# A gate of tanh(softplus) in another form, and the token stage in two staggered halves, in a vision tower kernel

### What does this kernel compute?

```python
x = _unfold_patches(inputs)                       # 16 images x 64 patches x 256
g = _noisy_linear(x, W1_w, W1_b, W1_sw, W1_sb, eps_in1, eps_out1)
x_gate = g * jnp.tanh(jax.nn.softplus(g))
x_inner = _noisy_linear(x, W2_w, W2_b, W2_sw, W2_sb, eps_in2, eps_out2)
x = x_gate * x_inner
x = x @ W3_w.T + W3_b                             # 128 features
h = _pos_encoding(x)
...
h = h + attention(layernorm(h))                   # 8 heads of 64, relative positions
h = h + mixture_of_8_experts(layernorm(h))
h = h + softmax(X X^T) X,       X = layernorm(h)
h = h + expert_choice_mixture(layernorm(h))
```

### Which lines change?

The gate factor is written as `1 - exp(-ln(1 + u(u+2)/2))` with `u = exp(g)`, so that ScalarE uses Exp and Ln alone; the Sigmoid and the sum with the gate go, a product `(u+2)u` on VectorE and a second Exp on ScalarE come. The minus sign is carried by `minus_gate`. Each half goes through the gate by itself; the first half is embedded and normalized while the second is in its gate. The second half's embedding is in bank 4 instead of 6, the position table in bank 6 instead of 4, and the second half is turned through bank 7. The 12 dummy matmuls around the first turn go, and position matmuls stand between the transposes. The high parts of the projection weights are copied in three pieces. The explicit load of the Exp table goes.

```diff
-E_CAP = float(np.exp(40.0))
+U_MAX = float(np.exp(20.0))
+def embed_bank(c):
+    return (5, 4)[c]
@@ GpSimd
+                pool.wait_ge(S["qkv_w_hi"], n + 1)
...
-            pool.wait_ge(S["qkv_w_hi"], 1)
-            pool.wait_ge(S["mixed"], 2)
+            rstd_of(0, 0)
             low_third(0)
-            for c in range(2):
-                rstd_of(0, c)
             low_third(1)
             low_third(2)
+            rstd_of(0, 1)
@@ ScalarE
-            for c in range(2):
+            def gate_exp(c):
                 act.wait_ge(S["gate_full"], c + 1)
                 act.activation(u[:, c], bank[2 * c][:], ACT.Exp, bias=bn[:, 0:1]).then_inc(S["gate_exp"], 1)
-                act.wait_ge(S["gate_cap"], c + 1)
-                act.activation(softplus[:, c], u[:, c], ACT.Ln, bias=1.0, scale=0.5).then_inc(S["gate_log"], 1)
-            for c in range(2):
-                act.wait_ge(S["gate_sum"], c + 1)
-                act.activation(u[:, c], softplus[:, c], ACT.Sigmoid).then_inc(S["gate_sigmoid"], 1)
+            def gate_rest(c):
+                act.wait_ge(S["gate_odds"], c + 1)
+                act.activation(odds[:, c], odds[:, c], ACT.Ln, bias=1.0, scale=0.5).then_inc(S["gate_log"], 1)
+                act.wait_ge(S["gate_log"], c + 1)
+                act.activation(odds[:, c], odds[:, c], ACT.Exp, scale=-1.0).then_inc(S["gate_rest"], 1)
+            def copy_embed(c):
+                act.wait_ge(S["ln_stats"], (c + 1) * TH)
+                act.activation(h_a[:, c * TH:(c + 1) * TH].rearrange("p t x -> p (t x)"), bank[embed_bank(c)][:], ACT.Copy)\
+                    .then_inc(S["h_ready"], 1)
+            gate_exp(0)
+            gate_rest(0)
+            gate_exp(1)
+            gate_rest(1)
             act.wait_ge(S["in_qkv"], 16)
-            act.activation(qw_hi[:], qw[:], ACT.Copy).then_inc(S["qkv_w_hi"], 1)
+            for n in range(3):
+                cols = slice(n * HEADS * HD, (n + 1) * HEADS * HD)
+                act.activation(qw_hi[:, cols], qw[:, cols], ACT.Copy).then_inc(S["qkv_w_hi"], 1)
+            copy_embed(0)
...
-            for c in range(2):
-                act.wait_ge(S["ln_stats"], (c + 1) * TH)
-                act.activation(h_a[:, c * TH:(c + 1) * TH].rearrange("p t x -> p (t x)"), bank[5 + c][:], ACT.Copy)\
-                    .then_inc(S["h_ready"], 1)
-            act.preload_act_table(ACT.Exp)
             turned_hi(0, 7, slice(0, HALF))
-            copy_q(0, range(NP))
+            copy_q(0, (0,))
+            copy_embed(1)
+            copy_q(0, (1, 2, 3))
...
-            turned_hi(1, 4, slice(HALF, TOK))
+            turned_hi(1, 7, slice(HALF, TOK))
@@ TensorE
-            (gate and inner of both halves; then encode both; then embed both; then position)
+            noisy(0, 0, "gate_full")
+            noisy(0, 1, "inner_full")
+            noisy(1, 0, "gate_full")
+            encode(0)
+            embed(0)
+            noisy(1, 1, "inner_full")
+            encode(1)
+            def position(np_):
+                return mm(bank[6][:, np_ * L:(np_ + 1) * L], pw[0:FREQS, np_ * P:(np_ + 1) * P],
                           cst[0:FREQS, SINS:SINS + L], start=True, stop=True)
...
-            keep_busy(6, 7)
-            turn(0, 0, 7, xn)
-            keep_busy(6, 0)
+            for t in range(TH):
+                pe.wait_ge(S["ln_out"], t + 1)
+                last = pe.transpose(bank[7][:, t * P:(t + 1) * P], xn[:, t], ident)
+                if t == TH - 1:
+                    last.then_inc(S["turned"], 1)
+                last = position(t)
+            last.then_inc(S["emb_full"], 1)
+            embed(1)
             project(0)
-            pe.wait_ge(S["emb_ready"], 1)
-            turn(0, 1, 4, xn)
+            pe.wait_ge(S["xt_lo"], 1)
+            turn(0, 1, 7, xn)
             scores(2)
             project(1)
@@ VectorE
+            def gate_odds(c):
+                dve.wait_ge(S["gate_exp"], c + 1)
+                dve.tensor_scalar(u[:, c], u[:, c], U_MAX, None, ALU.min).then_inc(S["gate_cap"], 1)
+                dve.wait_ge(S["gate_cap"], c + 1)
+                dve.scalar_tensor_tensor(out=odds[:, c], in0=u[:, c], scalar=2.0, in1=u[:, c], op0=ALU.add, op1=ALU.mult)\
+                    .then_inc(S["gate_odds"], 1)
+            def minus_gate(c):
+                dve.wait_ge(S["noisy_b"], 2)
+                dve.wait_ge(S["gate_full"], c + 1)
+                dve.tensor_scalar(gate[:, c], bank[2 * c][:], bn[:, 0:1], -1.0, ALU.add, ALU.mult).then_inc(S["gate"], 1)
+            def mix(c):
+                dve.wait_ge(S["gate_rest"], c + 1)
+                dve.wait_ge(S["gated_inner"], c + 1)
+                dve.scalar_tensor_tensor(out=mixed[:, c], in0=odds[:, c], scalar=1.0, in1=inner[:, c],
+                                         op0=ALU.subtract, op1=ALU.mult).then_inc(S["mixed"], 1)
+            gate_odds(0)
+            minus_gate(0)
+            gated_inner(0)
+            mix(0)
+            gate_odds(1)
...
+            embed_stats(0)
+            minus_gate(1)
+            gated_inner(1)
             dve.wait_ge(S["h_ready"], 1)
             norm_apply(0, 0, embedded)
+            mix(1)
+            turned_lo(0, 7, slice(0, HALF))
+            dve.wait_ge(S["emb_full"], 1)
+            dve.tensor_copy(k_emb[:, :, B], bank[6]...).then_inc(S["emb_ready"], 1)
+            embed_stats(1)
             dve.wait_ge(S["h_ready"], 2)
-            norm_apply(0, 1, embedded, slice(0, 3))
-            turned_lo(0, 7, slice(0, HALF))
-            norm_apply(0, 1, embedded, slice(3, TH))
+            norm_apply(0, 1, embedded)
```

More of the change, by code:

```diff
@@ L66, in tower @@
              "eps_abs", "eps_sqrt", "eps_sign", "eps_root", "noise_outer", "noisy_w", "noisy_b", "pe_bias", "out_bias",
-             "gate_full", "inner_full", "gate", "gate_cap", "gate_exp", "gate_log", "gate_sum", "gate_sigmoid",
+             "gate_full", "inner_full", "gate", "gate_cap", "gate_exp", "gate_odds", "gate_log", "gate_rest",
              "gated_inner", "mixed", "embed_full", "h_ready",
@@ L136, in tower @@
             u = sb(tok, "u", 2, HALF)
-            softplus = sb(tok, "softplus", 2, HALF)
+            odds = sb(tok, "odds", 2, HALF)
             inner = sb(tok, "inner", 2, HALF)
@@ L626, in _, with noisy @@
             keep_busy(16, 7)
-            for c in range(2):
+            def noisy(c, layer, full):
                 pe.wait_ge(S["in_x0"] if c == 0 else S["in_x1"], 16)
[L630 to L634, removed]
@@ L636, in _, with encode @@
-            pe.wait_ge(S["in_consts"], 16)
-            pe.wait_ge(S["pe_bias"], 1)
-            for c in range(2):
+                pe.wait_ge(S["noisy_w"], layer + 1)
+                for kt in range(KT):
+                    last = mm(bank[2 * c + layer][:], wn[:, layer, kt], x_in[:, c, kt], start=kt == 0, stop=kt == KT - 1)
+                last.then_inc(S[full], 1)
+            def encode(c):
+                pe.wait_ge(S["in_consts"], 16)
+                pe.wait_ge(S["pe_bias"], 1)
                 for t in range(TH):
-                    mm(bank[5 + c][:, t * P:(t + 1) * P], ident, pe_b3[:], start=t == 0, stop=False)
@@ L641, in _, with embed @@
-            pe.wait_ge(S["in_small"], 16)
-            for c in range(2):
+                    mm(bank[embed_bank(c)][:, t * P:(t + 1) * P], ident, pe_b3[:], start=t == 0, stop=False)
+            def embed(c):
+                pe.wait_ge(S["in_small"], 16)
                 pe.wait_ge(S["mixed"], c + 1)
                 for t in range(TH):
-                    last = mm(bank[5 + c][:, t * P:(t + 1) * P], mixed[:, c, t * P:(t + 1) * P], sml[:, W3:W3 + X],
+                    last = mm(bank[embed_bank(c)][:, t * P:(t + 1) * P], mixed[:, c, t * P:(t + 1) * P], sml[:, W3:W3 + X],
@@ L646, in _ @@
                               start=False, stop=t == TH - 1)
                 last.then_inc(S["embed_full"], 1)
-            pe.wait_ge(S["in_pos"], 16)
-            for np_ in range(NP):
-                last = mm(bank[4][:, np_ * L:(np_ + 1) * L], pw[0:FREQS, np_ * P:(np_ + 1) * P],
+            noisy(0, 0, "gate_full")
[5 more added lines that the diff above has]
+            encode(1)
@@ L652, in _ @@
+            def position(np_):
+                return mm(bank[6][:, np_ * L:(np_ + 1) * L], pw[0:FREQS, np_ * P:(np_ + 1) * P],
                           cst[0:FREQS, SINS:SINS + L], start=True, stop=True)
-            last.then_inc(S["emb_full"], 1)
             def project(c):
@@ L677, in qkv_bank_free @@
                 if n < 12:
-                    if n in (4, 5):
-                        pe.wait_ge(S["h_ready"], n - 3)
-                        pe.wait_ge(S["ln_out"], (n - 3) * TH)
+                    if n == 4:
+                        pe.wait_ge(S["h_ready"], 1)
+                        pe.wait_ge(S["ln_out"], TH)
+                    if n == 5:
+                        pe.wait_ge(S["emb_ready"], 1)
                     if n >= 6:
@@ L684, in qkv_bank_free @@
```

(53 more changed lines are left out.)

### Where does the old version spend its time?

One profiled execution on the slowest core, in us unless ns is written; L12 is line 12 of the kernel. 1 busy time (PEld: TensorE's weight loads), 2 busy tenths in 40 slices (PEclk: granted clock), 3 DMA queues, 4 the chain that ended last, 5 costly groups with the idle time before them and its releaser, 6 DMA issues.

```text
span 222.1 us, 4280 instructions
## 1 busy us (share of the span) xinstructions
PE 201.3 (91%) x1499; PEld 155.3 (70%) x1505; DVE 157.1 (71%) x363; ACT 132.0 (59%) x233; POOL 78.4 (35%) x76
## 2 busy tenths in 40 slices
PE   7797999998647999999999999999999897689993
PEld 3256686866646888788888888888888562379973
DVE  4377573587898679978777777777786849984323
ACT  5157657887646589676767676767664233454520
POOL 0005981025246010854444444443433303470000
PEclk9999999999999999999999999999999999999999
DMA  5999505866780000061413141511110000000003
GB/s 174 315 358 263 245 0 122 174 134 128 160 215 24 3 0 0 10 189 56 135 46 146 51 138 43 146 44 53 38 58 0 0 3 1 0 3 0 0 0 94
DMA packets 28065, 19.83 MB, mean 89 GB/s; under 512 B 23696, under 2 KB 25040, under 8 KB 27920
## 3 DMA queue, kind: packets, MB, share of 16 engines
q1 hardware_dynamic: 28048, 19.61, 31.7%
HBM read 15.90 MB, written 3.70 MB: 88 GB/s over the span
## 4 chain that ended last, share of the span: by engine, by line
PE 72%; DVE 14%; DMA 5%; ACT 3%; issue 2%; POOL 2%; SPq 1%; DVEq 0%; ACTq 0%
PE banks L609 18%; PE banks L610 17%; PE banks L611 17%; PE banks L950 3%; PE banks L719 3%; DMA x_in<-x_cols 3%; PE banks L633 3%; DMA rel_sb<-rel_dram 2%; PE banks L972 2%; PE banks L770 2%; PE banks L617 2%; DVE xn L1071 1%; DVE onehot L1328 1%; DVE stats L1057 1%; PE banks L623 1%
## 5 line engine op out<-in xcount | busy, mean ns | idle before, releaser
L510 ACT ACTIVATE banks<-banks,b 128x512 f32<-128x512 f32 x64 | 40.3, 662 | 16.4 <-PE banks L611 13.9
L1173 DVE TENSOR_TENSOR hid_lo<-banks,hid_hi 128x512 fp32r<-128x512 f32 x64 | 40.9, 681 | 0.0
L1182 DVE CAST hid_hi<-banks 128x512 fp32r<-128x512 f32 x32 | 21.9, 686 | 14.3 <-ACT banks L510 14.3
L325 POOL TENSOR_TENSOR w_lo<-raw,w_hi 128x1024 fp32r<-128x1024 f32 x8 | 19.2, 2400 | 24.8 <-ACT w_hi L521 23.9
L343 POOL TENSOR_TENSOR acc<-acc,scaled 128x512 f32<-128x512 f32 x15 | 19.5, 1297 | 18.4 <-DVE scaled L1222 18.2
L609 PE MATMUL banks<-xt_hi,w_hi 128*128 128x512 f32 x64 | 25.8, 403 | 0.0
L611 PE MATMUL banks<-xt_hi,w_lo 128*128 128x512 f32 x64 | 25.4, 397 | 0.0
L610 PE MATMUL banks<-xt_lo,w_hi 128*128 128x512 f32 x64 | 25.4, 397 | 0.0
L610 PE MATMUL banks<-hid_lo,w_hi 128*128 128x512 f32 x64 | 25.2, 394 | 0.0
L609 PE MATMUL banks<-hid_hi,w_hi 128*128 128x512 f32 x64 | 25.1, 393 | 0.0
L611 PE MATMUL banks<-hid_hi,w_lo 128*128 128x512 f32 x64 | 24.9, 389 | 0.0
(11 more groups left out here) (201 smaller groups left out, 417.6 us busy)
## 6 DMA issues: line engine op xcount, KB each, us to landing
raw<-moe SPq DMA_DIRECT2D x8, 512.0 KB, 5.2
comb_bc<-comb_dram SPq DMA_DIRECT2D x8, 512.0 KB, 4.2
m<-moe SPq DMA_DIRECT2D x1, 2060.0 KB, 8.7
rel_dram<-pos_sb SPq DMA_DIRECT2D x8, 256.0 KB, 3.4
rel_sb<-rel_dram SPq DMA_DIRECT2D x16, 128.0 KB, 3.7
x_in<-x_cols SPq DMA_DIRECT2D x2, 512.0 KB, 6.6
rel_dram<-pads SPq DMA_DIRECT2D x4, 256.0 KB, 6.8
qw<-qkv_w SPq DMA_DIRECT2D x1, 768.0 KB, 9.0
```

What stands on the lines that cost most here:

```text
L325: pool.tensor_tensor(w_lo[j][:], raw[j][:], w_hi[j][:].bitcast(F32), ALU.subtract)\
L510: act.activation(bank[ft][:], bank[ft][:], ACT.Silu, bias=b1[j][:, ft:ft + 1]).then_inc(S["silu"], 1)
L1173: dve.tensor_tensor(hid_lo[:, c, ft], bank[ft][:], hid_hi[:, c, ft].bitcast(F32), ALU.subtract)\
L1182: dve.tensor_copy(hid_hi[:, c, 2 * pair + 1], bank[2 * pair + 1][:]).then_inc(S["h_hi"], 1)
```

### How fast was the old version?

| | |
|---|---|
| median of 3 runs | 223.07 us |
| the profiled execution's own time | 224.9 us |
| its span, first to last instruction | 222.1 us |
| TensorE busy | 201.3 us (91%) |
| VectorE / ScalarE / GpSimd busy | 157.1 / 132.0 / 78.4 us |
| granted TensorE clock, all 40 slices | 0.9 or more |
| min of `u` (L1041) / Ln (L408) / sum (L1047) / inner (L1036), one each | 0.43 / 0.63 / 0.69 / 0.75 us |
| copy of a half of `h_a` (L453) / `xt_hi` (L417) / `xt_lo` (L1076) | 0.60 / 0.60 / 0.69 us |
| dummy matmuls of `keep_busy` (L623), whole kernel | 18.5 us |

### What did the forecast say?

A serial chain of small steps up to the first projection was taken to bound the start, with TensorE full afterwards. Projections at about 22.0 instead of 24.51 us save 2.5: 223.07 - 2.5 = 220.6 us, range 219.5 to 222.0.

### Did it help?

New time over old: 0.9914, so faster.

The changed kernel takes 221.87 us, median of 19 runs (220.17 to 225.19), against 223.34 us of the kernel before, median of 19 runs (222.71 to 224.41). The ratio is 0.9914, 95% interval 0.9896 to 0.9933, so the change saves 0.86% or 1.9 us by the ratio; the medians differ by 1.5 us. The mean granted clock of an execution is TensorE's clock averaged over it (1.0 is 2.4 GHz throughout), and it turns out to matter. The profiled execution of the changed kernel took 221.59 us, with a span of 219.8 us.

A forecast was written before the change was run, and what follows sets the result against it.

The forecast's parts named there:

- The place and the size of the gain: Start of the first projection: about 22.0 us instead of 24.51, so 2.5 us saved and a kernel of 220.6 us.
- TensorE passes on what the chain gives up: From the first projection on, TensorE is full (25.98 of 26.50 us), so time saved before it moves the whole rest forward.
- The smaller danger: Between the q copies, the copy of the second half of `h_a` can hold up a bank for some tenths.
- Two terms of that sum: Ahead of the projections: ScalarE's steps, ending `xn` at 20.1 us, then transpose, `xt_hi` and `xt_lo`, to 21.8 us.
- ScalarE's queue: Limits the first half: gate steps to 16.3 us, weight copy 1.8 to 18.1, `h_a` copy to 18.7, `xn` to 20.1.
- The four tiles of `xn`: First half's normalization after the copy of `h_a`: 0.33 us each, ending at 20.1 us.
- The sum: Steps from the second half's gate to the projections, starting at about 22.0 us; then 223.07 - 2.5 = 220.6 us.
- little should be lost on the way: From the projections to the kernel's end: nearly all of the 2.5 us saved should reach the total.
- the chance given to the clock: Projections at half clock for some 7 us cost over 3.5 us, giving 224.1 us; 0.07 was the chance for slower.
- the strongest way to lose: Without twelve dummies and with TensorE thinly used from about 17.7 to 21 us, its clock could halve during projections.

### Why was the prediction right within its range, and 1.3 us too low?

**The main cause.** The kernel went from 223.34 to 221.87 us (ratio 0.9914, 0.9896 to 0.9933) because the first half of the tokens reaches its projections about 2.4 us earlier, at 22.1 instead of 24.5 us where the clock holds, and TensorE is full from there on. A table load of 1.28 us has left the chain, and the first half is embedded and normalized under the second half's gate. In over half of the executions part of that gain is lost again: 1.3 us in 8 of 28 and 2.3 us in 8 more. In the profiled one of them TensorE's granted clock was at 1.2 GHz from about 21.3 to 24.7 us, right where the projections begin; where it fell in the others is not known. With five dummy matmuls in TensorE's idle stretch of 1.2 us ahead of the first transpose, and nothing else changed, the same chip gave 220.87 instead of 222.06 us.

**The place and the size of the gain: right.** The forecast had the first projection at 22.0 us and the kernel at 220.6 us. With the clock at full the changed kernel's first projection started at 22.11 us, and twelve such executions have a median of 220.67 us, which is 2.7 us under 223.34 where the forecast took 2.5 us off 223.07. That TensorE passes on what the chain gives up was right too: the first scores came at 29.37 us instead of 31.78. The smaller danger that it named, a bank held up by the copy of the second half of `h_a` between the q copies, did not show: from the first projection to the first scores both kernels took 7.3 us.

**Two terms of that sum were mis-sized, and cancelled.** ScalarE's queue was faster than forecast: the weight copy in three pieces took 1.56 instead of 1.8 us, the second half's gate began and ended 0.3 us earlier, and the copy of `h_a` ended at 18.0, not 18.7. The four tiles of `xn` were done at 19.4 instead of 20.1. The forecast then let the transposes follow `xn` at once, but each had a position product behind it, and together they took 0.62 us where `xn` came every 0.33, so the last transpose started at 20.4. With those products moved ahead of the transposes the second embedding started 0.55 us earlier. The sum was right at 22.1 for a reason that was half luck.

**The step that failed: "little should be lost on the way", and the chance given to the clock.** The sum put nothing in for the clock. The forecast named the clock as the strongest way to lose, with the right cause (the twelve dummy matmuls go, TensorE is thinly used from 17.7 to 21 us), but as a rare event (0.07 for slower) of over 3.5 us. It was a common event of smaller size: 16 of 28 executions had a mean clock of 0.991 or less, and the median was 221.96 us in the group at 0.990 to 0.991 and 222.94 below it, against 220.67 at full. Below 0.99 the clock must have been low for longer or a second time, about twice as long by an estimate from the means (mostly 0.985 to 0.981, against 0.991); no profile shows such an execution. The profiled execution, at 0.991, shows the price of one fall: an embedding of 1.78 instead of 1.09 us, and the projection matmuls at 0.43 instead of 0.23 us until the clock was back at 24.7, so that the first scores came 1.4 us later. The Trainium skill, in "TensorE: Matmul & The Clock Gate", section "What's actually happening", says that what watches TensorE's activity runs on freely and is not reset when a kernel starts, so that the same kernel changes clock at different points from run to run. The executions here fit that: TensorE was busy 0.41 and 0.46 of 1.50 us in the thin stretch of two executions of one program, and the clock fell behind it in the first and not in the second. That the free run is the reason is not shown by any run here.

**The dummies were not idle weight.** Twelve of them, around the first turn, were taken out of the kernel before and nothing else changed. None of ten executions was then at full clock, where ten of 19 had been, and that kernel took 224.65 us against 223.94 (ratio 1.0037, 1.0004 to 1.0070).

**What the new gate and the stagger each brought.** With the new gate in the old order, the kernel before went to a ratio of 0.9969 (0.9938 to 1.0000), about 0.7 us (1.2 us between the medians), with the projections at 22.9 us. The Trainium skill, in "ScalarE: Activation LUTs", section "Table sets: the hidden batching unit", has Exp and Ln in one set; the traces agree, with the Sigmoid's load of 1.28 us gone and no load between Exp, Ln and Exp. The remaining 0.8 us to 22.1 are the stagger's with all its reordering. In time it is worth more than that where the clock holds (ratio 0.9882 with the five dummies, on another chip, against 0.9969); why is not shown, and the parts of it were not tried one by one.

**What the two profiles overstate.** Their spans differ by 2.3 us, more than the medians' 1.5, though the first scores came only 1.0 us earlier in the profiled execution of the changed kernel. Most of the rest, 1.1 us, comes from two reads in the attention stage, which bring `rel_sb`, the relative positions that VectorE adds to the scores. In the kernel before, the additions waited for them (the time in square brackets):

```profile
55.86 0.69 DVE L1103 TENSOR_TENSOR score<-score,rel_sb 128x512 f32<-128x512 f32 x1 [1.33 <-DMA rel_sb<-rel_dram]
...
59.89 0.69 DVE L1103 TENSOR_TENSOR score<-score,rel_sb 128x512 f32<-128x512 f32 x1 [0.66 <-DMA rel_sb<-rel_dram]
```

and in the changed kernel only the first of the two did:

```profile
54.45 0.69 DVE L1154 TENSOR_TENSOR score<-score,rel_sb 128x512 f32<-128x512 f32 x1 [0.97 <-DMA rel_sb<-rel_dram]
...
57.73 0.77 DVE L1154 TENSOR_TENSOR score<-score,rel_sb 128x512 f32<-128x512 f32 x1
```

The first wait is 0.36 us shorter. The second addition came 4.03 us after it in the kernel before, because its read took 5.47 us to land, and 3.28 us after it in the changed kernel. Whether that read is slower in the kernel before as a rule can't be told from one profile of it.

### What carries over to other kernels?

Ahead of a reordering that makes one engine's wait shorter, look at what keeps TensorE's clock up in that stretch, and count dummy matmuls as part of the work: where they go, put as many back as fit into the wait that is left. When the times of one kernel spread by more than 1%, sort the executions by granted clock before looking for anything else. A small product put between the steps of a chain is free only if chain step and product together are faster than what feeds them.

### What did the runs show of the hardware that was not expected?

- The clock can fall while TensorE is busy: it was busy 2.00 of 2.00 us from 19 to 21 us in the changed kernel, with short fp32 transposes and products behind an idle stretch, and fell at about 21.3 us. The other profile of that kernel has the same 2.00 of 2.00 us and no fall.
- Where it falls decides what it costs. The kernel before had a mean clock of 0.989 to 0.992 in 8 of 17 executions on one chip, and their median, 223.24 us, was not above the 223.36 us of the nine at full clock; on another chip nine of 19 at 0.981 to 0.992 had 223.94 us against 223.42. In the changed kernel the same 0.99 cost 1.3 us.
- Four fp32 transposes of 128 columns and four fp32 products of 64 columns (two records each in the trace), in turn, took 0.62 us a pair at full clock, where transposes alone followed `xn` every 0.32 us.
